# Weights of four attention layers loaded in other pieces and waited for by need, one root for two norms, separate banks for first jobs

**Profiler page.** One profiled execution on the slowest core, in us unless ns is written; L12 is line 12 of the kernel. 1 busy time (PEld: TensorE's weight loads), 2 busy tenths in 40 slices (PEclk: granted clock), 3 DMA queues, 4 the chain that ended last, 5 costly groups with the idle time before them and its releaser, 6 DMA issues. The chain is left out here.

```text
span 2313.7 us, 37453 instructions
## 1 busy us (share of the span) xinstructions
PE 1984.7 (86%) x12497; PEld 1187.8 (51%) x12497; DVE 1399.5 (60%) x3185; ACT 1125.1 (49%) x2849; POOL 656.8 (28%) x940
## 2 busy tenths in 40 slices
PE   6679999879996897855999997885999999599997
PEld 3425545434443554634666665664666665244444
DVE  6468889544433663575666665553666665567662
ACT  5325555534431665332555553432666666167762
POOL 7434341100003532201111102623444332423312
PEclk9859999989997888967999998976999999589996
DMA  1143221186662330001000001002000000434321
GB/s 35 30 94 76 62 68 43 36 196 142 147 147 54 92 79 22 22 6 38 1 2 1 1 1 26 8 21 48 1 2 1 2 1 1 108 86 83 80 45 26
DMA packets 122063, 111.82 MB, mean 48 GB/s; under 512 B 57191, under 2 KB 94484, under 8 KB 119572
## 3 DMA queue, kind: packets, MB, share of 16 engines
q1 hardware_dynamic: 88596, 108.39, 20.3%
q10 hardware_dynamic: 33280, 1.05, 0.7%
HBM read 93.21 MB, written 15.20 MB: 47 GB/s over the span
## 5 line engine op out<-in xcount | busy, mean ns | idle before, releaser
L960 DVE TENSOR_REDUCE L_xattn_mx<-L_xattn_psS 128x1 f32<-128x512 f32 x512 | 326.2, 682 | 114.3 <-PE L_xattn_psS L1085 110.1
L1195 ACT ACTIVATE L_xattn_PT<-L_xattn_psT 128x512 f32<-128x512 f32 x512 | 283.2, 600 | 96.0 <-PE L_xattn_psT L1097 90.6
L1085 PE MATMUL L_xattn_psS<-L_xattn_KR,L_xattn_QR 72*128 72x512 bf16 x512 | 213.2, 421 | 42.6 <-DVE L_xattn_mx L960 21.1
L605 ACT ACTIVATE L_attn_pr<-L_attn_psS,L_attn_negm 128x256 f32<-128x256 f32 (+1 forms) x512 | 222.4, 446 | 51.3 <-PE L_attn_psS L522 33.6
L401 DVE TENSOR_REDUCE L_attn_negm<-L_attn_psS 128x2 f32<-128x512 f32 x256 | 164.9, 686 | 114.4 <-PE L_attn_psS L512 114.2
L1097 PE MATMUL L_xattn_psT<-L_xattn_QR,L_xattn_KR 75*128 75x256 bf16 x1024 | 198.3, 279 | 3.8 <-ACT L_xattn_PT L1195 1.6
L1111 PE MATMUL L_xattn_psO<-L_xattn_PT,L_xattn_V 128*32 128x256 f32 x2048 | 191.2, 395 | 3.2 <-ACT L_xattn_PT L1195 1.1
L2071 DVE TENSOR_TENSOR L_ffn_act<-L_ffn_act,L_ffn_cwb 128x512 f32<-128x512 f32 x128 | 86.7, 691 | 128.1 <-ACT L_ffn_act L2201 104.4
L512 PE MATMUL L_attn_psS<-L_attn_qk 64*128 64x256 f32 x1024 | 146.0, 403 | 10.3 <-ACT L_attn_pr L605 10.3
L2201 ACT ACTIVATE L_ffn_act<-L_ffn_psU 128x512 f32<-128x512 f32 (+1 forms) x132 | 78.5, 597 | 133.7 <-PE L_ffn_psU L2136 129.9
L2136 PE MATMUL L_ffn_psU<-L_ffn_hT,L_ffn_wup 128*128 128x512 f32 x256 | 131.7, 604 | 13.7 <-ACT L_ffn_act L2201 13.7
(11 more groups left out here) (543 smaller groups left out, 3961.3 us busy)
## 6 DMA issues: line engine op xcount, KB each, us to landing
L_ffn_cwb<-L_ffn_weights_by_expert SPq DMA_DIRECT2D x64, 512.0 KB, 13.5
L_xattn_KR<-L_xattn_k_parts SPq DMA_DIRECT2D x96, 192.0 KB
L_xattn_QR<-L_xattn_q_parts SPq DMA_DIRECT2D x32, 288.0 KB
L_xattn_k_parts<-L_xattn_ks SPq DMA_DIRECT2D x48, 128.0 KB, 2.3
L_xattn_ctxT<-in_ctx SPq DMA_DIRECT2D x24, 192.0 KB, 3.7
L_attn_QR<-L_attn_q_parts SPq DMA_DIRECT2D x16, 288.0 KB
L_attn_KR<-L_attn_k_parts SPq DMA_DIRECT2D x48, 96.0 KB
L_xattn_q_parts<-L_xattn_qs SPq DMA_DIRECT2D x48, 64.0 KB, 2.1
```

What stands on the lines that cost most here:

```text
L605: ins = nc.scalar.activation(pr[n % 3][:, r, t, 0:width], psS[(2 * n + r) % 3][:, t, 0:width], ACT.Exp, bias=negm[:, n % 4, t, r:r + 1], a ...
L960: nc.vector.reduce_max(mx[:, b % 2, u, hd:hd + 1], psS[n % 2][:], AX.X).then_inc(s_used, 1)
L1085: ins = nc.tensor.matmul(psS[n % 2][:, i * keys:(i + 1) * keys], QR[b % NB][0:PAIR, hd, t * P:(t + 1) * P], KR[b % NB][0:PAIR, hd, :], sta ...
L1195: nc.scalar.activation(PT[n % NPT][:, 2 * u:2 * u + 2], psT[i % NPS][:], ACT.Exp).then_inc(exp_ready, 1)
```

**Timings so far.**

- time before, median of 3: 2316.65 us (2312.74 to 2319.49)
- profiled execution, its own time: 2315.46 us
- its span in the trace: 2313.7 us
- granted TensorE clock, mean: 0.903
- TensorE busy (share of the span): 1984.7 us (86%)
- VectorE: 1399.5 us (60%)
- ScalarE: 1125.1 us (49%)
- GpSimd: 656.8 us (28%)
- first instruction of layer 1 / 6 / 9: 100.55 / 1078.15 / 1583.79 us

**Computes.**

```python
def _layernorm(x, axis=-1, eps=1e-05):
    m = jnp.mean(x, axis=axis, keepdims=True)
    v = jnp.var(x, axis=axis, keepdims=True)
    return (x - m) / jnp.sqrt(v + eps)
...
def _L2_attn_ref(x, Wq, Wkv, Wo, bo):            # causal
    q = (x @ Wq).reshape(B, N, H, Dh).transpose(0, 2, 1, 3)
    kv = x @ Wkv
    ...
    p = jnp.where(causal_mask, 0.0, jnp.exp(s - gm))
    ...
    return out @ Wo + bo
...
def _L3_attn_ref(x, w_down_q, w_down_kv, w_up_q, w_up_k, w_up_v, w_out, ln_scale, ln_bias):
    residual = x
    mu = jnp.mean(x, axis=-1, keepdims=True)
    var = jnp.mean((x - mu) ** 2, axis=-1, keepdims=True)
    h = (x - mu) * jax.lax.rsqrt(var + LN_EPS) * ln_scale + ln_bias
    c_q = h @ w_down_q.T
    c_kv = h @ w_down_kv.T
    q = (c_q @ w_up_q.T).reshape(b, s, H, DH).transpose(0, 2, 1, 3)
    k = (c_kv @ w_up_k.T).reshape(b, s, H, DH).transpose(0, 2, 1, 3)
    v = (c_kv @ w_up_v.T).reshape(b, s, H, DH).transpose(0, 2, 1, 3)
    q = _apply_rope_subspace(q, DR)
    k = _apply_rope_subspace(k, DR)
    ...
    out = out @ w_out.T + residual
...
def _L0_xattn_ref(query, key_value, Wq, bq, Wk, bk, Wv, bv, Wo, bo):
    q = (query @ Wq + bq).reshape(B, Nq, H, D).transpose(0, 2, 1, 3)
    k = (key_value @ Wk + bk).reshape(B, Nkv, H, D).transpose(0, 2, 1, 3)
    v = (key_value @ Wv + bv).reshape(B, Nkv, H, D).transpose(0, 2, 1, 3)
    attn = jnp.einsum('bhqd,bhkd->bhqk', q, k) * scale
    attn = jax.nn.softmax(jnp.clip(attn, -CLAMP, CLAMP), axis=-1)
    return jnp.einsum('bhqk,bhkd->bqhd', attn, v).reshape(B, Nq, Cq) @ Wo + bo
...
x = x + _L3_attn_ref(_layernorm(x, axis=-1), ...)
```

**Patch.** In the 64-wide layers the query and key weights are laid out by the host as two halves of the head pairs, each half one transfer with a semaphore of its own; values, tables, output weights and, in L3_attn, the down projection with gain and shift (one packed transfer, first in the queue) have semaphores of their own, and TensorE waits for each at the first job that needs it. The exponential's table is asked for at the start of the layer by a one-element activation. The first batch is normalised on VectorE instead of GpSimd. In L3_attn the inner norm's factor is taken from the variance of x, so that its moments, its pass of statistics and its separate root fall away, and both sets of rows are scaled from x. The addition of the bias or the normalised rows to x moves two steps into the batch. In the 8-wide layers T, Q and K of the first batch get banks of the later stages, query weights and both biases are one transfer, the loads of constant rows go behind the first spread, and in the cross-attention layers V of the first batch comes one step later and the second batch's split into parts moves from VectorE to GpSimd.

```diff
-        wq, wk, wv = sb("wq", [P, H * DH]), sb("wk", [P, H * DH]), sb("wv", [P, H * DH])
+        HALF = H * DH // 2
+        wqk, wv = sb("wqk", [P, 2, 2, HALF]), sb("wv", [P, H * DH])
...
         @block.sync
         def _(sp):
-            for dst, src in loads:
-                sp.dma_start(dst, src).then_inc(loaded, 16)
+            if not causal:
+                sp.dma_start(down[:], d["down_pack"]).then_inc(down_loaded, 16)
+            sp.dma_start(wqk[:, 0], d[f"{pre}_qk"][:, 0]).then_inc(half_loaded[0], 16)
+            if not causal:
+                sp.dma_start(rope[:], d["rope"]).then_inc(rope_loaded, 16)
+            sp.dma_start(wv[:], d[f"{pre}_v"]).then_inc(v_loaded, 16)
+            sp.dma_start(wqk[:, 1], d[f"{pre}_qk"][:, 1]).then_inc(half_loaded[1], 16)
+            out = d[f"{pre}_Wo"] if causal else d[f"{pre}_w_out"]
+            sp.dma_start(wo[:], out.rearrange("(n p) c -> p n c", p=P)).then_inc(o_loaded, 16)
+            if causal:
+                sp.dma_start(bo[:], rows(d[f"{pre}_bo"]).to_broadcast((P, D))).then_inc(o_loaded, 16)
...
+            def root(b):
+
+                pool.wait_ge(moments, b + 1)
+                wait(pool, h_ready, TB * (b - 2))
+                var = moments_s[b % 2][:, :, 1]
+                if not causal:
+                    link(nc.gpsimd.tensor_scalar(veps[b % 2][:, 1], var, 1.0 + LN_EPS, LN_EPS * LN_EPS, ALU.mult, ALU.add))
+                link(nc.gpsimd.tensor_scalar(veps[b % 2][:, 0], var, LN_EPS, None, ALU.add))
+                nc.gpsimd.tensor_tensor(rstd[b % 2][:], veps[b % 2][:], m.half[:, 0:NR * TB].rearrange("p (r t) -> p r t", r=NR), ALU.pow).then_inc(rooted, 1)
...
-            def inner_norm(b):
-                pool.wait_ge(moments2, b + 1)
...
-                for t in range(TB):
-                    nc.gpsimd.tensor_scalar(hi[:, t], h[b % 2][:, t], moments2_s[b % 2][:, t, 0:1], rstd2[:, t:t + 1], ALU.subtract, ALU.mult).then_inc(hi_ready, 1)
...
-                if n >= 0 and b < B:
-                    if at == 4:
-                        norm(b)
-                    if at == 6 and not causal:
-                        inner_norm(b)
+                if n >= 0 and at == 2:
+                    if b - 2 < B:
+                        add_rest(b - 2)
+                if n >= 0 and b < B and at == 4:
+                    norm(b)
...
-            def inner_moments(b):
...
+            def first_rows():
+                dve.wait_ge(rooted, 1)
+                r, dst = (0, h[0]) if causal else (1, hi[0])
                 for t in range(TB):
...
+                    nc.vector.tensor_scalar(dst[:, t], m.x[:, 0, t], moments_s[0][:, t, 0:1], rstd[0][:, r, t:t + 1], ALU.subtract, ALU.mult).then_inc(first_h, 1)
...
         @block.tensor
         def _(pe):
-            pe.wait_ge(loaded, 16 * len(loads))
-            if causal:
-                pe.wait_ge(wq_scaled, 1)
-
             def run(group):
                 kind, b, j = group[0]
+                if b == 0:
+                    if kind == "C":
+                        pe.wait_ge(down_loaded, 16)
+                    elif kind == "V":
+                        pe.wait_ge(v_loaded, 16)
+                    elif kind == "O":
+                        pe.wait_ge(o_loaded, 16 * (1 + causal))
+                    elif kind == "P":
+                        half = (j if causal else j // 2) // (NP // 2)
+                        pe.wait_ge(half_loaded[half], 16)
+                        if causal:
+                            pe.wait_ge(wq_scaled[half], 1)
...
         @block.scalar
         def _(act):
-            act.wait_ge(loaded, 16 * len(loads))
+            def scale_half(i):
+                act.wait_ge(half_loaded[i], 16)
+                nc.scalar.mul(wqk[:, i, 0], wqk[:, i, 0], SCALE).then_inc(wq_scaled[i], 1)
+
+            nc.scalar.activation(warm[:], m.half[:, 0:1], ACT.Exp)
             if causal:
-                nc.scalar.mul(wq[:], wq[:], SCALE).then_inc(wq_scaled, 1)
+                scale_half(0)
+            else:
+                act.wait_ge(down_loaded, 16)
...
             for n in range(FIRST, LAST):
+                if causal and n == 1:
+                    scale_half(1)
...
-    LEAD, PREP, STAGE, EARLY, DVE_SPLITS = (HH + 6, 38, 7, 3, 2) if from_ctx else (HH + 10, 52, 9, 4, 3)
+    LEAD, PREP, STAGE, EARLY, DVE_SPLITS = (HH + 6, 38, 7, 3, 1) if from_ctx else (HH + 10, 52, 9, 4, 3)
...
-        jobs[max(H * b - LATE_V, FIRST) if from_ctx else at + 8 * (b > 0)].append(("V", b, 0))
+        jobs[max(H * b - LATE_V, FIRST + 1) if from_ctx else at + 8 * (b > 0)].append(("V", b, 0))
...
+        def bank_of(job):
+
+            kind, b, _ = job
+            if b == 0 and kind in "TQ":
+                return psT["TQ".index(kind)][:].rearrange("p k s -> p (k s)")
+            return psS[0][:] if b == 0 and kind == "K" else psM[:]
...
-            loads = [(wk_s[:], m.dram[wk], qk_loaded), (wq_s[:], m.dram[wq], qk_loaded)]
+            loads = [(wk_s[:], m.dram[wk], qk_loaded), (wqb[:], m.dram[wq if bq is None else f"{pre}_q_pack"], qk_loaded), (wv_s[:], m.dram[wv], v_loaded)]
...
-            sp.wait_ge(ones_set, 1)
-            for i in range(NB):
-                sp.dma_start(KR[i][PAIR:PAIR + PARTS], ones[:]).then_inc(rows_set, 16)
+
+            def one_rows():
+                sp.wait_ge(ones_set, 1)
+                for i in range(NB):
+                    sp.dma_start(KR[i][PAIR:PAIR + PARTS], ones[:]).then_inc(rows_set, 16)
...
                     if kind == "spread":
                         spread(b)
+                        if b == 0:
+                            one_rows()
...
-                wait(pe, psM_read, place[job])
+                bank = bank_of(job)
+                if not (b == 0 and kind in "TQK"):
+                    wait(pe, psM_read, place[job])
```

More of the change, by code:

```diff
@@ L247, in layer_attention_heads64 @@
         bank_read = [sem(f"bank_read{i}") for i in range(2)]
+        half_loaded, wq_scaled = ([sem(f"{v}{i}") for i in range(2)] for v in ("half_loaded", "wq_scaled"))
         block = es.enter_context(nc.Block())
@@ new lines, in scale_rows @@
+            def scale_rows(b, r, dst, done):
+                for t in range(TB):
+                    nc.gpsimd.tensor_scalar(dst[:, t], m.x[:, b, t], moments_s[b % 2][:, t, 0:1], rstd[b % 2][:, r, t:t + 1], ALU.subtract, ALU.mult).then_inc(done, 1)
+            def norm(b):
+                root(b)
+                if not causal:
+                    if b >= 2:
+                        await_job(pool, ("T", b - 2, 0))
+                    if b >= 1:
+                        scale_rows(b, 1, hi[b % 2], hi_ready)
+                elif b >= 2:
+                    await_job(pool, ("T", b - 2, 0))
+                if b >= 1 or not causal:
+                    wait(pool, added, b - 1)
+                    scale_rows(b, 0, h[b % 2], h_ready)
@@ L296, in norm, with add_rest @@
+            def add_rest(b):
+                if b >= 1 or not causal:
+                    pool.wait_ge(h_ready, TB * (b + (not causal)))
+                else:
+                    pool.wait_ge(first_h, TB)
                 other = bo[:, None, :].to_broadcast((P, TB, D)) if causal else h[b % 2][:]
                 if causal:
-                    pool.wait_ge(loaded, 16 * len(loads))
+                    pool.wait_ge(o_loaded, 16 * 2)
                 nc.gpsimd.tensor_tensor(m.x[:, b], m.x[:, b], other, ALU.add).then_inc(added, 1)
-            def inner_norm(b):
-                pool.wait_ge(moments2, b + 1)
[L303 to L307, removed]
-                    nc.gpsimd.tensor_scalar(hi[:, t], h[b % 2][:, t], moments2_s[b % 2][:, t, 0:1], rstd2[:, t:t + 1], ALU.subtract, ALU.mult).then_inc(hi_ready, 1)
@@ L421, in combine @@
                 nc.vector.tensor_tensor(aoT[b % 2][:, j], psOR[:, 0], spread[n % 2][:], ALU.mult).then_inc(ao_ready, 1)
[L423 to L427, removed]
+            find_moments(0)
+            first_rows()
+            find_moments(1)
+            if not causal:
+                dve.wait_ge(rope_loaded, 16)
             for n in range(FIRST, LAST):
@@ L588, in read @@
                     else:
-                        nc.scalar.activation(hT[b % 2][:], bank[:, 0], ACT.Identity, bias=shift[:], scale=gain[:]).then_inc(free, 1)
+                        nc.scalar.activation(hT[b % 2][:], bank[:, 0], ACT.Identity, bias=shift, scale=gain).then_inc(free, 1)
                 elif kind == "C":
@@ L1053, in run @@
                     pe.wait_ge(o_loaded, 16 * 2)
-                wait(pe, psM_read, place[job])
+                bank = bank_of(job)
+                if not (b == 0 and kind in "TQK"):
+                    wait(pe, psM_read, place[job])
                 if kind == "Q":
-                    ins = nc.tensor.matmul(psM[:, 0:S], wq_s[:], hT[:], start=True, stop=True)
+                    ins = nc.tensor.matmul(bank[:, 0:S], wq_s, hT[:], start=True, stop=True)
                 elif kind == "K":
```

(12 more changed lines are left out.)

118 lines of the change are left out of this document (52 added, 66 removed).

**Effect.** Change in run time: -1.2%.

The changed kernel takes 2289.31 us (median of 4 executions, 2284.59 to 2295.43), the kernel before 2314.69 us on the same chip (2310.67 to 2319.49). The ratio is 0.9878, 95% interval 0.9855 to 0.9901: 28 us faster by the ratio, 25 us by the medians, with 2289 us forecast.

What follows compares the result with a forecast made beforehand. Five barrier-separated layer starts were to give the gain, with TensorE setting the steady pace. 7.3 + 12.8 + 6.0 + 1.5 = 27.6 us, from 2316.65 to 2289 us, 8 times in 10 between 2279 and 2301.

Steps and rivals of the forecast that it cites:

- L3_attn: Layer start: with one root and scaling on VectorE, transpose near 1586.6, first up projection 1590.8 instead of 1603.62; 12.8 us saved.
- L1_attn: The layer's start was put at 1.5 us saved, with no row or mechanism given.
- cross attention: Starts of two layers: fewer loads, separate bank and second batch's split off VectorE save 3 us each, 6.0 in the sum.
- L2_attn: Layer start: first projection near 1083.3 instead of 1089.28 saves 6.0 us; with the table load hidden, 7.3 us.
- The first half of the weights: L2_attn's start: a quarter of the roughly 2 MB should be there near 1082.6, the first load being issued at 1078.15.
- The table load: L2_attn: the 1.28 us load in front of the first exponential is hidden too, raising 6.0 us to 7.3.
- Taking the second batch's split off VectorE: Cross-attention starts: moving this split off VectorE gives 1 us or so in each of two layers.
- fewer loads: Cross-attention starts, where keys wait for the last small bias load: two loads fewer give about 1 us per layer.
- own banks: Cross-attention starts, where the transpose waits for the key reads: the separate bank gives another 1 us per layer.
- The rival: Cross-attention ramps: values job and slower GpSimd split lose over 10 us each, projection loads late; near 2320 us; slower 0.02.
- The steady parts: Behind the layer starts: TensorE sets the pace; if it is kept, what a start gives back comes off the end.

**Why the forecast was right.**

The forecast was 2289 us and the time is 2289.31. The cause is the forecast one; that the figure agrees to 0.3 us is luck. The sum put the gain at 27.6 us, the medians show 25.4, the ratio 28 with an interval of 23 to 34, and the terms' errors cancelled in part: L3_attn and L1_attn were put 1.6 and 1.5 us too high, cross attention 1.1 us too low. The main cause stands as it was given: in the two layers with 64-wide heads the first work waited for the last weight load, and now waits for its own. With all loads awaited at once again, and nothing else put back, the kernel took 2308.17 us (the kernel before 2318.78 on that chip), and these two layers were 6.0 and 7.5 us longer. The change to the 64-wide layers alone gave 17.1 us, the change to the 8-wide layers alone 8.2. The terms, one by one:

- L2_attn, forecast 7.3 us, measured 7.4. The first half of the weights was put at 4.4 us after the start of the layer and came at 4.36. How that figure was found is not said: a quarter of the bytes in a quarter of the 8.85 us would be 2.2 us, so 2 us or more that don't go by the bytes must be in it. The first projection moved 5.7 us, forecast 6.0. The table load, forecast 1.3, is worth 1.4: without the early one-element exponential, the first real one comes 1.42 us later behind the same copy. That is the load's 1.28 us and 0.1 us more, since the load starts only when the copy has ended, while the exponential overlaps its end. By the Trainium skill (ScalarE: Activation LUTs, "What ACT_TABLE_LOAD costs") a switch costs 1283 ns for the load and about as much again for a drain, 2.66 us in all; the load agrees with the 1.28 us of this trace, the whole does not: 1.42 us were lost here, and the measurement decides.

- L3_attn, forecast 12.8 us. Its first up projection comes 12.24 us sooner (7.59 instead of 19.83 after the layer's start), but the layer gained 11.2. Of the missing 1.6 us, 0.5 lie before the transpose, which was put at 2.8 us after the start and came at 3.27. The other 1.0 is a step that failed, namely that moving GpSimd's work would cost nothing behind the start. Root and both scalings (of the inner rows, normalised twice, which the projections read, and of the outer rows, normalised once, which are added to x) now come in one piece. It holds GpSimd for 4.3 us, and the copy of the fifth head pair's reciprocals, which TensorE needs, was 0.91 us late. With the outer rows scaled two steps later that 1.0 us came back. It is lost only once, while the layer's pipeline still runs at its head; the later batches have room for it.

- What made up the 12.2 us was not told apart in the forecast, and the parts do not add. Waiting by need is worth 7.6 us with the new transfers. With one wait for all, six transfers instead of fifteen are worth 4.7, as SyncE issues the last one 5.2 us sooner. With waits by need the old fifteen cost only 2.5. One root instead of two is worth 3.7 us, and only because no load hides it any more: before, the twice normalised rows were ready 7.3 us after the layer's start, and the last load landed at 15.6.

- Cross attention, forecast 3 us for each of two layers: the first exponential comes 3.8 and 3.3 us sooner in the profiled pair, 1.7 to 4.1 and 3.2 to 4.6 over the profiles of all kernels with the same 8-wide order. That layer 10's length fell by only 1.2 us is no loss of the change: its part behind the first exponential takes 255 to 264 us, by the clock it is granted, with old code and new. Inside, the sizes were wrong, and they made up for each other. Taking the second batch's split off VectorE, put at 1 us, is worth 4.7 and 4.4: with it back VectorE first waits 3.6 us for ScalarE's keys while the scores stand in their banks. The values job behind the first scores, named in the forecast as a risk and not priced by itself, costs 3.2 and 2.9 us, because it holds the one shared bank when the next keys want it. Net 1.5 and 1.2 us. The rest comes in front of the first scores: fewer loads give 0.5 and 0.35 us, not 1, and at the issue of the spread (the queries and keys coming back from DRAM) own banks give 1.1 and 0.6 us and the later place of the constant rows, which the forecast left out, 1.4 and 1.2. How much of that reaches the first scores is open, since the time from this issue to the scores varies by more.

- L1_attn, forecast 1.5 us: nothing at the start, and no row was named for the term. Its first scores come at 18.28 us instead of 18.02; over all profiles they come at 17.5 to 18.3 with the change and at 17.6 and 18.0 without. The keys' matmuls do start 1.05 us sooner, but the query's split and transfers go in front of the keys', and the earlier keys only wait longer. The 3.8 us that the layer's length shows arise in two places where the kernel before was granted a lower clock: 93 to 107 us after the layer's start (0.56 before, 0.80 after) and 155 to 165 us (0.75 before, 1.00 after). They are no gain of this change: the kernel with only the 64-wide change has this layer at 193.36 us, shorter still.

- The rival (both ramps lose over 10 us and the loads come late, 2320 us) had half a mechanism: the values job does cost 3 us in each ramp. But GpSimd's split lies beside the path, since moving it back to VectorE cost 4.7 and 4.4 us, and the first half of the weights landed on time.

- The steady parts kept their pace, as forecast: from the second batch on L2_attn is ahead by 7.4 to 7.5 us at every eighth head pair, L3_attn by 11.2 to 11.3.

A version with the values job in front of the scores again and the norm in two pieces took 2285.81 us, against 2293.86 for the changed kernel on the same chip and 2316.89 for the one before. That is 8 us, where the marks inside the layers give 7; the two intervals against the kernel before, 0.9828 to 0.9886 and 0.9853 to 0.9921, overlap.

**What to carry to other kernels.**

Let each engine wait for the transfer that its next job reads, and put the transfers in the order of the jobs. If one wait for all must stay, count the transfers: issuing fifteen one after the other held the last one back by 5.2 us against six. When the loads no longer hold the start, look at once for what holds it next, since here one root out of two, worth nothing before, became worth 3.7 us. A job moved to where an engine is idle can still cost, through the bank it holds and through the order of the engine that must read it; ask who wants that bank next. Where stages are separated by barriers, measure at marks inside each stage, not by the stage's length, and use a stage that nobody touched as the gauge of what one execution does to the next.

**What the runs showed of the hardware that was not expected.**

- One and the same code takes two lengths. Layer 0, which no kernel here changed, took 96.8 to 97.6 us in four of the profiles, 102.5 to 103.5 in seven and 99.2 in one. The two profiles shown above had a granted clock of 0.97 and 0.88 over those 100 us. The steady part of layer 10, from its first exponential to its end, is another case, whatever the version of the code: 255.3 to 256.3 us at a granted clock of 0.95 (four profiles), 257.4 to 260.4 at 0.94 (four), 260.5 to 263.6 at 0.93 (four). So one execution resolves no less than 6 us in total, while a mark such as L3_attn's transpose stands at 3.27 to 3.28 in every kernel that doesn't touch it.

- The starts run at the lower clock level. Over the first 18 us of L3_attn after the change the granted clock is 0.50 (1.2 GHz), and 0.95 over the next 18:

```profile
1574.00:1592.00 18.00, 10.12 (x34) 6.02 (x34) 5.77 (x16) 2.64 (x4) 10.25 (x14) 0.50 0.46 153
1592.00:1610.00 18.00, 16.17 (x114) 10.34 (x112) 12.52 (x24) 11.27 (x40) 6.21 (x7) 0.95 0.01 2
```

  Four matmuls of 64x256 by 128 took 1.22 us at the head of this layer before and 0.70 in its steady part. A shorter start didn't change the level in it: before, the granted clock was 0.52 over the first 28 us.

- The same spread of queries and keys, issued at the same time after the start of L0_xattn (11.9 to 12.2 us), let the first scores begin 7.1 to 9.8 us later: of seven cases three lay at 7.1 to 7.6, two at 8.2 to 8.3 and two at 9.5 to 9.8. Which of them comes, no run here settles. Two more kernels, issued at 13.1 and 13.3 us, took 9.5 and 9.8. With the constant rows issued ahead of the spread it was 6.8 to 7.4 us in three kernels, so their new place is a suspect in layer 1. In layer 10 the two orders don't differ: 7.2 to 8.3 us behind, 7.2 to 7.6 ahead.
